# Output products of a value tile over 512 columns, without their first halves ahead

**Profiler page.** One profiled execution on the slowest core, in us unless ns is written; L12 is line 12 of the kernel. 1 busy time (PEld: TensorE's weight loads), 2 busy tenths in 40 slices (PEclk: granted clock), 3 DMA queues, 4 the chain that ended last, 5 costly groups with the idle time before them and its releaser, 6 DMA issues.

```text
span 3037.6 us, 35011 instructions
## 1 busy us (share of the span) xinstructions
PE 2995.1 (99%) x13054; PEld 2279.8 (75%) x13054; DVE 1262.2 (42%) x1717; ACT 1052.6 (35%) x1313; POOL 1044.8 (34%) x526
## 2 busy tenths in 40 slices
PE   9999999999999999999999999999999999999998
PEld 7878888888888888887878888888888744444443
DVE  3140001410014100131048888865233259999962
ACT  2131111331113211133167887853434222222232
POOL 4434444464444444446431211243333511111110
PEclk9999999999999999999999999999999999999999
DMA  4333333253332333325420110134222411111420
GB/s 175 104 97 121 121 111 102 94 175 128 111 100 94 128 120 110 99 98 170 129 83 28 45 38 28 56 93 150 80 86 76 167 35 42 56 52 45 156 76 0
DMA packets 145840, 287.02 MB, mean 94 GB/s; under 512 B 10961, under 2 KB 85969, under 8 KB 144466
## 3 DMA queue, kind: packets, MB, share of 16 engines
q1 hardware_dynamic: 105602, 259.31, 26.5%
q10 hardware_dynamic: 39120, 26.38, 2.7%
q0 software_dynamic: 1024, 0.07, 0.1%
HBM read 240.10 MB, written 45.62 MB: 94 GB/s over the span
## 4 chain that ended last, share of the span: by engine, by line
PE 93%; DVE 5%; issue 1%; ACT 1%; POOL 0%; DMA 0%; ACTq 0%; POOLq 0%
PE ps L315 24%; PE ps L316 24%; PE ps L317 24%; PE ps L1724 14%; PE ps L1664 2%; PE ps L1825 1%; PE ps L1798 1%; DVE hT_hi L1063 1%; DVE hT_lo L1065 1%; PE ps L1837 0%; DVE g_t L1331 0%; DVE u_t L1204 0%; PE ps L1531 0%; PE ps L1785 0%; PE ps L1769 0%
## 5 line engine op out<-in xcount | busy, mean ns | idle before, releaser
L930 POOL TENSOR_TENSOR w_lo<-raw,w_hi 128x1024 fp32r<-128x1024 f32 x272 | 654.3, 2406 | 835.8 <-ACT w_hi L538 723.0
L538 ACT ACTIVATE w_hi<-raw 128x1024 fp32r<-128x1024 f32 x224 | 237.5, 1060 | 929.3 <-PE ps L317 925.1
L315 PE MATMUL ps<-hT_hi,w_lo 128*128 128x512 f32 x1024 | 404.5, 395 | 8.9 <-DVE hT_lo L1065 4.9
L315 PE MATMUL ps<-w_hi,x_lo 128*128 128x512 f32 x1024 | 399.5, 390 | 3.9 <-POOL w_lo L930 3.9
L316 PE MATMUL ps<-w_lo,x_hi 128*128 128x512 f32 x1024 | 399.3, 390 | 0.0
L317 PE MATMUL ps<-w_hi,x_hi 128*128 128x512 f32 x1024 | 399.2, 390 | 0.0
L317 PE MATMUL ps<-hT_hi,w_hi 128*128 128x512 f32 x1024 | 398.7, 389 | 0.0
L316 PE MATMUL ps<-hT_lo,w_hi 128*128 128x512 f32 x1024 | 398.7, 389 | 0.0
L1120 DVE TENSOR_SCALAR stage<-ps,colt 128x512 f32<-128x512 f32 x64 | 48.1, 751 | 607.2 <-PE ps L317 597.2
L1087 DVE TENSOR_TENSOR h<-ps,b1row 128x512 f32<-128x512 f32 x64 | 39.7, 683 | 619.0 <-PE ps L317 619.0
L315 PEld LDWEIGHTS ps<-hT_hi,w_lo 128*128 128x128 f32 x1024 | 192.3, 188 | 54.2 <-DVE hT_lo L1065 12.3
(11 more groups left out here) (183 smaller groups left out, 4896.9 us busy)
## 6 DMA issues: line engine op xcount, KB each, us to landing
raw<-in_w_units SPq DMA_DIRECT2D x272, 512.0 KB, 3.5
raw<-s_T SPq DMA_DIRECT2D x64, 512.0 KB, 4.6
s_T<-stage ACTq DMA_DIRECT2D x64, 256.0 KB, 2.3
at_T<-out_st SPq DMA_DIRECT2D x64, 256.0 KB, 2.3
at_t<-at_T SPq DMA_DIRECT2D x32, 512.0 KB, 3.3
raw<-in_x_units SPq DMA_DIRECT2D x24, 512.0 KB, 4.0
sup_d<-st SPq DMA_DIRECT2D x6, 768.0 KB, 3.7
b1row<-in_b ACTq DMA_DIRECT2D x16, 256.0 KB, 3.6
```

The lines of the kernel that those rows point to most:

```text
L315: pe.matmul(out, ll, rh, start=start, stop=False)
L538: act.activation(w_hi[u_slot(u, static)][:, :], raw[static % RAW][:, :], ACT.Identity).then_inc(hi_done, 1)
L930: pool.tensor_tensor(lo, raw[slot][:, :].rearrange("p (k b) -> p k b", k=2) if len(lo.shape) == 3 else raw[slot][:, :], hi.bitcast(F32), A ...
```

**Timings so far.**

| | before |
|---|---|
| median of three runs | 3041.03 us |
| profiled execution | 3039.46 us |
| its span | 3037.6 us |
| TensorE busy | 2995.1 us (99%) |
| VectorE, ScalarE, GpSimd busy | 42%, 35%, 34% |
| TensorE in the chain that ended last | 93% |
| mean granted TensorE clock | 0.996 |
| longest single wait of TensorE for another engine's data (line 315, on GpSimd's `s_lo`) | 4.7 us |

**Task.**

```python
out_r = jnp.einsum('bhnm,bhmd->bhnd', w, vr).transpose(0, 2, 1, 3).reshape(Bsz, N, D)
out_i = jnp.einsum('bhnm,bhmd->bhnd', w, vi).transpose(0, 2, 1, 3).reshape(Bsz, N, D)
attn_r = out_r @ Wo_r.T + bo_r
attn_i = out_i @ Wo_i.T + bo_i
```

**Change tried.** All eight output products of a tile now run over 512 columns. The first four no longer have a part that starts before `o_low` stands at 14.

```diff
             def outputs(t):
 
-                pe.wait_ge(o_low, t * 16 + 8)
                 if isinstance(t, int):
 
                     pe.wait_ge(split_done, U_B + RAW + U_X)
-                for j in range(4):
-                    output(t, j, slice(0, 256))
                 for j in range(8):
                     if j % 4 == 0:
 
                         pe.wait_ge(o_low, t * 16 + 14 + j // 2)
                     if j >= 4:
                         pe.wait_ge(wo_evac, t * 8 + j - 3)
-                    output(t, j, slice(256, 512) if j < 4 else slice(0, 512)).then_inc(wo_mm, 1)
+                    output(t, j, slice(0, 512)).then_inc(wo_mm, 1)
```

**Outcome.** Run time went up by 1.6%.

The changed kernel takes 3091.07 us (median of four runs, 3090.25 to 3091.62), against 3041.53 us for the kernel before in the same rounds: a ratio of 1.0163, with an interval of 1.0151 to 1.0176. That is slower by 49.5 us, where 34 us had been forecast. The time lies above the range that was given.

What follows compares the result with a forecast made beforehand. The prediction took TensorE to bound the kernel. A net loss of 3.6 us a tile, 29 us for eight tiles, plus 5 us for the lower clock gave 3075 us, with a range of 3067 to 3086 us.

Steps and rivals of the forecast that it cites:

- The direction and the wait: In each tile TensorE stands still about 4.0 us for the sixth low part; slower by over 0.2%: chance 0.95.
- The gain of the wide products: Output products of a value tile: four over all columns instead of in halves gain some 0.3 to 0.5 us a tile.
- The step that failed: Matmuls behind the 4.0 us wait run at 1.2 GHz in some tiles: 0 to 14 us, counted as 5.
- The strongest way to no loss: Split of the last quarters ends early, the wait vanishes, 8 x 0.4 us gained, 3038 us; within 0.2%: 0.03, faster: 0.02.

**Why the prediction was right about the direction, and wrong about the size.**

**The direction and the wait were right.** It was said that the first halves of the four output products cover the split of the last two quarters, and that without them TensorE stands still for about 4.0 us a tile. Measured: the first product starts 4.06 us later after the attention than before, and the view of waits has eight waits on VectorE's low parts, 30.7 us in all. This is the main cause of the outcome: with the products left in halves as before, and only the value of `o_low` that the first halves wait for raised from 8 to 14, the kernel took 3090.88 us, as long as with the whole change (3091.07 us) and 50 us longer than before.

**The gain of the wide products was there, but smaller.** Some 0.3 to 0.5 us a tile was forecast, since 96 half matmuls took 11.47 us and 48 whole ones 11.14 us. With the wait filled with matmuls, and so at the full clock, the eight wide products of a tile took 22.42 us in place of 22.61 us: 0.19 us. In a kernel whose first four products took other operands and waited for nothing, the eight took 22.18 us, and the kernel 3037.59 us, 3.2 us under the kernel before. That its 0.43 us a tile lie in the forecast is in part luck, as 0.27 of them came with the other operands. So the wait less the gain was 4.06 - 0.19 = 3.87 us a tile, where 3.6 us had been counted. The kernel with the wait filled lay 32.1 us above the kernel before, where 29 us had been counted for this part.

**The step that failed is the clock.** The prediction had seen the clock at 1.2 GHz behind the one wait of 4.7 us in the trace before, and put 1.8 us on it. It then held that a wait of 4.0 us would do so in some tiles, though perhaps not in each, and counted 5 us in all, in bounds of 0 to 14. In fact the clock fell behind the wait in each of the eight tiles, and in six of them for longer than behind that one wait: in the fifth tile, twelve matmuls ran at a granted clock of 0.50, one every 0.43 us in place of 0.23. In the first two tiles it was eight, with the first three still fast. With 33 matmuls of no use put into each wait, and the products starting just as late, the granted clock stayed at 1.00 and the kernel took 3072.86 us: 18.2 us of the loss are the clock. So the term measured 18 us where 5 was counted, and more than its upper bound of 14, as the six tiles lost 2.5 to 2.7 us each and not 1.8 (their length against that of the same tiles with the wait filled). That is most of what the forecast fell short by. Of the other 3 us some 2 are the smaller gain and the slightly longer wait; where the last one lies, no run shows. Why twelve or thirteen matmuls were slow in six tiles and eight in two, and only eight or nine behind the longer wait of 4.7 us in the kernel before, no run shows.

The sum of the fifth tile is 4.06 us of waiting, 2.58 us at the lower clock (the first 13 steps took 5.71 us, and 3.13 us with the wait filled), less the 0.19 us of the wide products: 6.45 us, which is what the tile grew by. Eight such tiles would be 51.6 us. The first two grew by 5.4 to 5.5 us and the others by 6.3 to 6.5 us, 49.5 us in all, as much as was measured. (The two profiled executions differ by 52.0 us; the other 2.5 us of that lie outside these stretches.)

The Trainium skill's page "TensorE: Matmul & The Clock Gate", section "HAM oscillation — how this bites in real kernels", describes a kernel that waits for data ahead of every tile and begins every tile at the lower clock. The trace agrees for six of the eight tiles, behind waits of 3.8 us; in the first two, behind waits of 3.9 and 3.8 us, three matmuls came ahead of the fall.

**The strongest way to no loss,** that the split of the last quarters would be over sooner with TensorE idle, didn't happen: VectorE's eight instructions took 5.73 us in both kernels.

**What to carry to other kernels.**

Work that looks like a mere fragment (a product cut in half, for a cost of 0.19 us a tile) can be the cover of another engine's latency; before it is merged, read what the whole piece would have to wait for, here the sixth of eight instructions of VectorE. When a change makes TensorE stand still for some 4 us in every pass of a loop, and the trace has a wait of like length with a halved clock behind it, count that loss in every pass, not in some, and allow for more than the one wait in the trace cost (here 2.3 us a tile on average, against 1.8 us there). If such a wait can't be avoided, matmuls of no use in it give back the second part of the loss (18 of 50 us here), but not the first.

**What the runs showed of the hardware.**

At the granted clock of 0.50, 24 matmuls over 256 columns run in the same 5.10 us as 12 over 512, so a cut in halves costs nothing there. At 1.00, two halves cost 2 x 0.119 = 0.238 us and the whole on the same operands 0.232 us; on other operands the whole took 0.227 us. The Trainium skill's page "TensorE: Matmul & The Clock Gate", section "Wait — 56ns, not 53.3ns?", names a fixed cost of about 2.5 ns for each matmul that shows only at 2.4 GHz. The trace agrees that a cost for each matmul shows only there, but it has 5 to 6 ns of it between two halves and a whole. The page's step at the lower clock for 512 columns, 426.7 ns, is the 0.43 us of this trace; its 215.7 ns at the upper one is less than the 227 to 232 ns measured here, and the measurement decides.

The clock doesn't fall at once: in the stretch of the wait itself the granted clock reads 0.87, and in the first two tiles three matmuls still ran at full speed behind it. In the first of them the granted clock reads 1.00 from 2028.90 to 2029.30 us and 0.50 from 2029.70 to 2032.50 us.
